# A transformer layer on one core: who takes the experts' tiles out of PSUM, who weighs them and who adds them

### What does this kernel compute?

```python
h = layernorm(x)
q, k, v = (split_heads(h @ w.T * s + b) for ...)
x = x + (softmax(q @ k.T / sqrt(8)) @ v).merge_heads() @ w_o.T * s_o + b_o
h = layernorm(x)
gate_probs = softmax(h @ gate_w.T + gate_b)              # 10 choices, 2 of them null
weights, selected = top_k(gate_probs, 2)
combine_w = ...                                          # (tokens, 8), the two weights normalised
expert_out = einsum('td,edh->teh', h, expert_w) + expert_b
out = x + einsum('te,teh->th', combine_w, expert_out)
```

### What was edited?

In every batch but the last all eight expert tiles are in ring A. ScalarE copies each, unweighed, into e_out. GpSimd multiplies the 128x1024 of one t in place by combine_w, then adds as before. In the last batch e0a and e0b go this way, and e1a to e3b stay in ring D; VectorE adds each of their 24 experts to y by one fused multiply and add out of PSUM.

```diff
--- before.py
+++ after.py
@@ -27,6 +27,7 @@
 W_DMAS = 5
 POOL_SETUP = 7
 LOADS = 12
+MIX_STEPS = 5
 NA, ND = 3, 4
 NPROBS = 12
 MAX_ROW, MAX_STEP = 6, 16
@@ -39,11 +40,11 @@
 
 
 TASKS = (
-    (3, "e2a", -2, "D"), (6, "ctx1", -1, "D"), (9, "rows1", 0, "A"), (10, "e2b", -2, "D"), (12, "ctx_t", -1, "A"),
+    (3, "e2a", -2, "A"), (6, "ctx1", -1, "D"), (9, "rows1", 0, "A"), (10, "e2b", -2, "A"), (12, "ctx_t", -1, "A"),
     (14, "v", 1, "D"), (16, "proj", -1, "D"), (20, "xn_t", 2, "A"), (21, "rows2", 0, "A"), (23, "q", 2, "A"),
-    (26, "xn2_t", -1, "A"), (27, "k", 2, "A"), (30, "logits", -1, "D"), (34, "e3a", -2, "D"), (38, "ctx0", 0, "D"),
-    (41, "rows3", 0, "A"), (43, "e3b", -2, "A"), (48, "e0a", -1, "D"), (52, "e0b", -1, "A"), (53, "rows0", 1, "A"),
-    (58, "e1a", -1, "D"), (62, "e1b", -1, "A"),
+    (26, "xn2_t", -1, "A"), (27, "k", 2, "A"), (30, "logits", -1, "D"), (34, "e3a", -2, "A"), (38, "ctx0", 0, "D"),
+    (41, "rows3", 0, "A"), (43, "e3b", -2, "A"), (48, "e0a", -1, "A"), (52, "e0b", -1, "A"), (53, "rows0", 1, "A"),
+    (58, "e1a", -1, "A"), (62, "e1b", -1, "A"),
 )
 
 EARLY = {"xn_t": 60, "q": 61, "k": 62}
@@ -88,7 +89,10 @@
 
     def ring_places():
 
-        ring_of = {name: ring for _, name, _, ring in TASKS}
+        def ring_of(name, b):
+            if b == B - 1 and name[0] == "e" and name[1] in "123":
+                return "D"
+            return next(ring for _, other, _, ring in TASKS if other == name)
         a_place, d_place = {}, {}
         for body in BODIES:
             for s in range(SLOTS):
@@ -97,7 +101,7 @@
                 for u in maxima_at(body, s):
                     d_place["s", u] = len(d_place)
                 for name, b in tasks_at(body, s):
-                    place = a_place if ring_of[name] == "A" else d_place
+                    place = a_place if ring_of(name, b) == "A" else d_place
                     place[name, b] = len(place)
         return a_place, d_place
 
@@ -182,15 +186,14 @@
         true_w = sb("true_w", [P, QT, NE])
         chosen = sb("chosen", [P, QT, NE])
         combine_w = sb("combine_w", [P, 2, QT, NE])
-        prod = sb("prod", [P, 2, NE, P])
+        e_out = sb("e_out", [P, 2, NE, P])
...
         eb_parts = sb("eb_parts", [1, 3, NE * P], BF16)
         sum4 = sb("sum4", [P, 4, P])
         sum2 = sb("sum2", [P, 2, P])
         sum1 = sb("sum1", [P, P])
-        last_sum4, last_sum2, last_sum1 = sb("last_sum4", [P, 4, P]), sb("last_sum2", [P, 2, P]), sb("last_sum1", [P, P])
         y = sb("y", [P, QT, P])
 
         w_loaded = sem("w_loaded")
@@ -255,15 +258,6 @@
         def d_tile(name, b):
             return d_bank[d_at[name, b] % ND]
 
...
         def loads_upto(b):
 
             return LOADS * (b + 1) + max(0, b - 1)
@@ -273,19 +267,6 @@
 
         def e_of(name):
             return int(name[1]), "ab".index(name[2])
-
-        def weigh_operands(eng, b, name):
-
-            t, half = e_of(name)
-            if t >= 2:
-                if b == B - 1 and t == 3:
-                    eng.wait_ge(last_mixed, 4)
-                else:
-                    wait(eng, mixed, 16 * b + 4 * (t - 1))
-            elif b > 0:
-                wait(eng, mixed, 16 * (b - 1) + 4 * (t + 3))
-            four = slice(NE // 2 * half, NE // 2 * (half + 1))
-            return e_tile(name, b)[:, :], combine_w[:, b % 2, t, four], prod[:, t % 2, four, :]
 
         def split_qk(eng, b, n, rest):
 
@@ -297,16 +278,6 @@
             eng.wait_ge(qk_split[n], 4 * b + 3)
             eng.tensor_tensor(qk_parts[:, n, 2, :], rest[:, :], qk_parts[:, n, 1, :],
                               ALU.subtract).then_inc(qk_split[n], 1)
-
-        def mix(eng, b, t, sums, steps, n):
-            four, two, one = sums
-            eng.tensor_tensor(four[:, :, :], prod[:, t % 2, 0:4, :], prod[:, t % 2, 4:8, :], ALU.add).then_inc(steps, 1)
-            eng.wait_ge(steps, n + 1)
-            eng.tensor_tensor(two[:, :, :], four[:, 0:2, :], four[:, 2:4, :], ALU.add).then_inc(steps, 1)
-            eng.wait_ge(steps, n + 2)
-            eng.tensor_tensor(one[:, :], two[:, 0, :], two[:, 1, :], ALU.add).then_inc(steps, 1)
-            eng.wait_ge(steps, n + 3)
-            eng.tensor_tensor(y[:, t, :], one[:, :], x1[:, b % 2, t, :], ALU.add).then_inc(steps, 1)
 
         @block.sync
         def _(sync):
@@ -360,10 +331,11 @@
                 b = body - 2
                 if 0 <= b < B:
                     if b == B - 1:
-                        sync.wait_ge(last_mixed, 8)
-                        sync.wait_ge(mixed, 16 * b + 8)
+                        for t in range(1, QT):
+                            d_taken(sync, f"e{t}b", b)
+                        sync.wait_ge(mixed, MIX_STEPS * (QT * b + 1))
                     else:
-                        sync.wait_ge(mixed, 16 * (b + 1))
+                        sync.wait_ge(mixed, MIX_STEPS * QT * (b + 1))
                     sync.dma_start(out_v[:, b, :], y[:, :, :].rearrange("p t d -> p (t d)")).then_inc(y_free, 16)
                 if 0 <= body + 1 < B:
                     put_max_rows(body + 1, 0)
@@ -422,6 +394,26 @@
                 a_made(pool, "xn_t", b - 1)
                 pool.tensor_tensor(xn[:, :, :], x_centred[:, :, :], per_token(rstd[:, QT * b:QT * b + QT]), ALU.mult)\
                     .then_inc(xn_ready, 1)
+
+            def mix(b, t):
+
+                n = MIX_STEPS * (QT * b + t)
+                of = e_out[:, t % 2, :, :]
+                a_taken(pool, f"e{t}a", b)
+                a_taken(pool, f"e{t}b", b)
+                pool.wait_ge(gate, GATE_STEPS * (b + 1))
+                pool.tensor_tensor(of, of, combine_w[:, b % 2, t, :].unsqueeze(2).to_broadcast([P, NE, P]), ALU.mult)\
+                    .then_inc(mixed, 1)
+                pool.wait_ge(mixed, n + 1)
+                pool.tensor_tensor(sum4[:, :, :], of[:, 0:4, :], of[:, 4:8, :], ALU.add).then_inc(mixed, 1)
+                pool.wait_ge(mixed, n + 2)
+                pool.tensor_tensor(sum2[:, :, :], sum4[:, 0:2, :], sum4[:, 2:4, :], ALU.add).then_inc(mixed, 1)
+                pool.wait_ge(mixed, n + 3)
+                pool.tensor_tensor(sum1[:, :], sum2[:, 0, :], sum2[:, 1, :], ALU.add).then_inc(mixed, 1)
+                pool.wait_ge(mixed, n + 4)
+                if t == 0:
+                    wait(pool, y_free, 16 * b)
+                pool.tensor_tensor(y[:, t, :], sum1[:, :], x1[:, b % 2, t, :], ALU.add).then_inc(mixed, 1)
 
             def normalise2(b):
                 pool.wait_ge(ln2, 3 * b + 2)
@@ -480,13 +472,8 @@
                     if name.startswith("mix"):
                         t = int(name[-1])
                         b = body - 1 if t < 2 else body - 2
-                        if 0 <= b < B - 1 or b == B - 1 and t % 2 == 0:
-                            n = 16 * b + (2 * t if b == B - 1 else 4 * t)
-                            e_taken(pool, f"e{t}a", b)
-                            e_taken(pool, f"e{t}b", b)
-                            if t == 0:
-                                wait(pool, y_free, 16 * b)
-                            mix(pool, b, t, (sum4, sum2, sum1), mixed, n)
+                        if 0 <= b < B - 1 or b == B - 1 and t == 0:
+                            mix(b, t)
 
         @block.scalar
         def _(act):
@@ -526,12 +513,10 @@
                     act.activation(qk_full[:, n, :], bank[:, :], ACT.Identity,
                                    scale=qk_scale[:, n:n + 1], bias=qk_bias[:, n:n + 1]).then_inc(a_done, 1)
                 else:
-                    act.wait_ge(gate, GATE_STEPS * (b + 1))
-                    a_made(act, name, b)
-                    bank, w, result = weigh_operands(act, b, name)
-                    for e in range(NE // 2):
-                        last = act.activation(result[:, e, :], bank[:, P * e:P * e + P], ACT.Copy, scale=w[:, e:e + 1])
-                    last.then_inc(a_done, 1)
+                    t, half = e_of(name)
+                    if b > 0 or t > 1:
+                        act.wait_ge(mixed, MIX_STEPS * (QT * b + t - 1))
+                    take(b, name, e_out[:, t % 2, 4 * half:4 * half + 4, :].rearrange("p e d -> p (e d)"), bank[:, :])
 
             act.wait_ge(pool_setup, POOL_SETUP)
             act.activation(table_warm[:, :], neg_half[:, 0:QT], ACT.Exp)
@@ -635,7 +620,7 @@
                                     ALU.mult).then_inc(d_done, 1)
                 elif name == "proj":
                     dve.wait_ge(xb_ready, b + 1)
-                    wait(dve, mixed, 16 * (b - 1))
+                    wait(dve, mixed, MIX_STEPS * QT * (b - 1))
                     V.scalar_tensor_tensor(
                         out=x1[:, b % 2, :, :].rearrange("p t d -> p (t d)"), in0=bank[:, :],
                         scalar=scales[:, 3:4], in1=x_bias[:, :, :].rearrange("p t d -> p (t d)"),
@@ -645,11 +630,24 @@
                         dve.wait_ge(gate, GATE_STEPS * b)
```

(48 more changed lines are left out.)

### Where does the old version spend its time?

How to read it: one execution, slowest core, us unless ns; L and a number is a source line. 1 busy time by engine, 2 the same in 40 slices (tenths; PEclk the granted TensorE clock), 3 DMA queues, 4 the chain that set the end, 5 groups by cost and what they waited for, 6 DMA issues and landing times.

```text
span 556.6 us, 8387 instructions
## 1 busy us (share of the span) xinstructions
PE 470.0 (84%) x2779; PEld 153.3 (28%) x2806; DVE 449.8 (81%) x949; ACT 350.1 (63%) x708; POOL 241.0 (43%) x383
## 2 busy tenths in 40 slices
PE   6189988897999888997999889997899789989783
PEld 4012321331223222432233222322232222322341
DVE  5996889889888887989788878989789978960357
ACT  2003788777677757676677666785777757777312
POOL 3954360262256424482266335472252233404525
PEclk8556999999999989999999989999999989999978
DMA  6402100400030002200040003100040000000001
GB/s 232 114 0 75 42 3 4 120 1 2 2 103 20 1 20 58 65 2 12 10 121 2 2 20 83 40 1 21 7 114 4 2 20 1 4 1 22 0 0 38
DMA packets 17954, 19.37 MB, mean 35 GB/s; under 512 B 2292, under 2 KB 15476, under 8 KB 17912
## 3 DMA queue, kind: packets, MB, share of 16 engines
q1 hardware_dynamic: 17912, 18.84, 12.0%
HBM read 3.23 MB, written 2.10 MB: 10 GB/s over the span
## 4 chain that ended last, share of the span: by engine, by line
PE 55%; DVE 23%; ACT 14%; issue 5%; DMA 1%; SPq 0%; another core or an unknown queue 0%; POOL 0%; ACTq 0%; DVEq 0%; POOLq 0%
PE pv_bank L834 18%; PE a_bank L812 11%; DVE neg_max L615 10%; ACT probs L545 8%; PE d_bank L821 6%; PE d_bank L891 5%; ACT prod L533 3%; PE a_bank L858 3%; PE a_bank L891 2%; ACT max_rows L503 2%; PE d_bank L887 2%; PE d_bank L878 1%; PE d_bank L862 1%; DMA w_exp<-experts 1%; PE d_bank L868 1%
## 5 line engine op out<-in xcount | busy, mean ns | idle before, releaser
L615 DVE TENSOR_REDUCE neg_max<-d_bank 128x1 f32<-128x512 f32 x512 | 326.1, 683 | 43.2 <-PE d_bank L821 40.8
L545 ACT ACTIVATE probs<-a_bank 128x512 f32<-128x512 f32 x512 | 278.3, 598 | 103.0 <-PE a_bank L812 101.5
L821 PE MATMUL d_bank<-k_rows,q_rows 64*128 64x512 bf16 x512 | 172.8, 400 | 27.2 <-DVE neg_max L615 13.3
L812 PE MATMUL a_bank<-q_rows,k_rows 64*128 64x512 bf16 x512 | 164.2, 387 | 16.2 <-ACT prod L533 4.5
L834 PE MATMUL pv_bank<-probs,v_ones 128*32 128x512 f32 x1024 | 137.9, 610 | 17.3 <-ACT probs L545 7.9
L303 POOL TENSOR_TENSOR sum<-prod 128x512 f32<-128x512 f32 x30 | 38.1, 1270 | 171.9 <-ACT prod L533 122.9
L812 PEld LDWEIGHTS a_bank<-q_rows,k_rows 64*128 64x128 bf16 x512 | 37.8, 94 | 180.8 <-ACT probs L545 126.4
L651 DVE TENSOR_TENSOR prod<-d_bank,combine_w 128x512 f32<-128x512 f32 x40 | 27.3, 690 | 35.9 <-PE d_bank L893 16.5
L821 PEld LDWEIGHTS d_bank<-k_rows,q_rows 64*128 64x128 bf16 x512 | 37.8, 94 | 47.4 <-DVE neg_max L615 32.1
L891 PE MATMUL d_bank<-w_exp,xn_t 128*128 128x512 f32 x80 | 48.1, 685 | 1.0 <-DVE neg_max L615 1.0
L503 ACT COPY max_rows<-a_bank 16x512 bf16<-16x512 bf16 x32 | 18.4, 575 | 40.7 <-PE a_bank L851 40.7
(11 more groups left out here) (123 smaller groups left out, 434.5 us busy)
## 6 DMA issues: line engine op xcount, KB each, us to landing
q_rows<-qk_parts SPq DMA_DIRECT2D x48, 128.0 KB
k_rows<-qk_parts SPq DMA_DIRECT2D x48, 128.0 KB
x_all<-x SPq DMA_DIRECT2D x8, 256.0 KB, 6.1
layer_out<-y SPq DMA_DIRECT2D x8, 256.0 KB, 2.0
w_exp<-experts SPq DMA_DIRECT2D x1, 512.0 KB
q_rows<-max_rows SPq DMA_DIRECT2D x32, 16.0 KB
q_rows<-zero_rows SPq DMA_DIRECT2D x6, 64.0 KB
vec_all<-vectors SPq DMA_DIRECT2D x1, 327.0 KB
```

The source lines that it names most:

```text
L545: act.activation(probs[:, a % NPROBS, :], a_tile("st", a)[:, :], ACT.Exp).then_inc(a_done, 1)
L615: V.reduce_max(neg_max[:, n % 2, t, c:c + 1], d_tile("s", u)[:, :], AX_X, negate=True)\
L812: T_.matmul(a_tile("st", a)[:, :], k_rows[b % 2][strip, pair, keys], q_rows[b % 2][strip, pair, :], start=True, stop=True).then_inc(a_fill ...
L821: T_.matmul(d_tile("s", u)[:, :], q_rows[b % 2][strip, pair, queries], k_rows[b % 2][strip, pair, :], start=True, stop=True).then_inc(d_fi ...
```

### What were the times without the change?

| what | value |
|---|---|
| TensorE busy | 470.0 us (84%), mean granted clock 0.944 |
| VectorE busy | 449.8 us (81%) |
| ScalarE busy | 350.1 us (63%) |
| GpSimd busy | 241.0 us (43%) |
| ScalarE weighs one expert (L533), 96 times | 27.3 us busy; four in a row take 1.14 us |
| ScalarE copies a 128x512 tile out of a_bank (L503, xn_t) | 593 ns |
| last stretch, 535 to 557 us: busy TensorE, VectorE, ScalarE, GpSimd | 12.23, 15.71, 4.66, 9.54 us |
| VectorE's last combine_w (L726) | starts at 543.07 us, takes 0.24 us |

### Did it help?

New time over old: 1.0269, so slower.

The changed kernel takes 571.11 us in the median (567.66 to 572.84, four runs), the kernel before 555.48 us (555.03 to 556.81, four runs). The ratio is 1.0269 with an interval of 1.0218 to 1.0321: 2.7% slower.

A forecast was written before the change was run, and what follows sets the result against it. The prediction took TensorE to set the pace in attention, held up at times by VectorE's maxima. It summed 555.7 - 5 (attention) + 1 (end) = 551.7 us, 8 in 10 between 545.5 and 557.0.

The forecast's parts named there:

- VectorE's relief, 5 us off: Attention: VectorE loses five weighings, 3.45 us a batch; TensorE's 12.7 us waiting for maxima sheds under half, 5 us off.
- the one about GpSimd: Attention: GpSimd, 43% busy, has room for products of an estimated 2.54 us, 10 us a batch; buffers free in time.
- the strongest way to slower: Attention: GpSimd's long products delay gate steps, maxima, no gain; end: fused steps 0.45 us each, 2.9 us more; 559.5 us.
- The end, 1.1 us on: Last batch: y released late, then 24 fused steps, together 7.9 us; VectorE ends at 555.3 instead of 554.2, 1.1 us lost.
- the prediction's 1.9 us: End: GpSimd's product ahead of batch 6's last sums releases y at 547.4 instead of 545.46, 1.9 us later.

### Why was the prediction wrong?

The prediction was 551.7 us, as 5 us off in attention and 1.1 us on at the end. The kernel took 571.11 us, 15.6 us more than the kernel before. Here attention is the stretch from the first projection's step on VectorE to the eighth's, and the end is what follows. In the two profiles attention grew by 9.8 us and the end by 4.0 us, and what lies before them shrank by 1.5 us (112.2 to 110.7 us): 12.3 us together. The other 3.3 us lie in the difference between the profiled executions and the medians.

**The main cause.** GpSimd's product for the fourth tile of a batch (t = 3) starts just as VectorE does the last steps of the next batch's gate, and such a step stands still until it ends: the gate step `chosen` took 1.79 us instead of 0.18 us. The maxima behind them come late, TensorE waits 3.3 us for one in five batches (1.4 us before), and around the end of each such wait it falls to the 1.2 GHz level, three times for 6.8 us and twice for 3.4 us. When GpSimd's product was made to wait for those gate steps and nothing else was changed, the changed kernel took 547.5 us instead of 571.1. When the kernel before got the same product and nothing else, it went from 556.2 to 567.2 us. When only the additions of the kernel before, for the same tile, were made to wait for the gate steps, it took 546.3 us. Both directions show the same cause.

**VectorE's relief, 5 us off: right in kind and nearly in size, but given back.** With this collision taken out of both kernels by such a wait, attention takes 399.3 us with the change and 403.2 us without it, 3.9 us less. Each figure is from one profiled execution. The collisions cost the changed kernel 24.6 us of attention (423.9 less 399.3) and the kernel before 10.9 us (414.1 less 403.2). The change adds 13.7 us of collisions and takes 3.9 us off, which makes up the 9.8 us.

**The step that failed** was the one about GpSimd: that at 43% busy it has room and its buffers come free before they are wanted, so that its products cost the sum nothing. It had room (51% busy after), and its buffers were late by little: in 105 to 465 us ScalarE waited 2.9 us in all for GpSimd's last addition before it could copy, and TensorE's waits for these copies came to 2.5 us. Neither was the question. What counts is what VectorE does while GpSimd works. The sum held no term for it, where the runs show 13.7 us. I named it only as the strongest way to slower, at 559.5 us, with the assumption that it would eat the 5 us and no more. The profile of before had the warning: the gate's denominator, a step of 128x4, took 1.03 us in the median of its eight executions and 0.16 us at the least, and at 383.68 us it began 0.25 us behind a GpSimd addition of 1.27 us. A product in front of that addition makes the stretch longer, and earlier: it now meets one step more.

The Trainium skill, page "SBUF — State Buffer", section "SBUF: two separate sides", says that a GpSimd instruction that reads SBUF and a VectorE instruction with two SBUF inputs take one shared pair of ports in turn, whole instruction by whole instruction. The traces here agree: 0.18 us of work took 1.79 us under a product of 1.90 us, and the gate step true_w, which started in the same moment as an addition, took 0.19 us while the addition took 1.32 us instead of 1.27 us. By that rule the product would have had to be read against every VectorE step with two SBUF inputs, and the sum would have had this term.

**The lower clock** was missing from the sum altogether. In 165 to 465 us the changed kernel was granted 0.95 and the kernel before 0.98. The stretches at the lower level are 27.2 us in the one (three of 6.8 and two of 3.4) and 10.2 us in the other (three of 3.4). Without the collision it was 1.00 in both kernels. How the 24.6 us divide between the five waits themselves and the slow stretches behind them was not measured apart: no run kept the one without the other. An estimate from these numbers: five waits that shrink from 3.3 to at most 0.8 us give some 12.5 us, and 27.2 us at half speed cost at most 13.6 us, so the two are of like size.

**The end, 1.1 us on: right in its mechanism, too small.** The profiles show 4.0 us. The store of batch 6 did release y late: VectorE stood idle 3.95 us before its first fused step (one expert multiplied and added to y), and with a tile of its own for the last batch the end shortened by 3.8 us. The release came 1.8 us later behind combine_w than before (3.95 us against 2.15), close to the prediction's 1.9 us. That is in part luck: the prediction had the product at 2.54 us and an earlier start of some 0.6 us for it, while it took 1.90 us and began no earlier against combine_w (3.28 us ahead of its end, 3.25 us before). And a fused step took 0.38 us with its gap where the prediction had 0.33 us, so 24 took 9.2 us instead of 7.9: from combine_w to VectorE's last step it was 10.9 us before and 13.1 us after, 2.2 us more. Another 2.3 us were not in the sum: a product for an earlier tile stood in GpSimd's queue in front of rstd, and from the last projection's step to the start of the normalised tile VectorE took 6.1 us instead of 3.9 us. The gate, 7.9 us instead of 9.1, gave 1.2 us back; it would have given more had a product and an addition not stretched its last steps to 1.66 us and 1.12 us. In both profiles TensorE was at the 1.2 GHz level for 6.8 us around the last gate. Small differences make up the rest.

### What carries over to other kernels?

Before work moves to GpSimd, list the VectorE instructions that will run beside it and read two operands from SBUF: here such steps stood still for nearly the whole of a GpSimd instruction, and short steps in a chain that TensorE depends on suffer most. Spare time on an engine says nothing about this. In a profile, look for one line whose executions differ severalfold (0.16 and 1.03 us here) and see what GpSimd did then. A wait that puts GpSimd's work behind the chain took 23.6 us off the changed kernel and 9.9 us off the one before.

### What did the runs show of the hardware?

- In the changed kernel each of the five waits of 3.32 us had a stretch at a granted clock of 0.50 around its end or behind it, of 6.8 or 3.4 us. In the kernel before three of the five waits of 1.43 us had one of 3.4 us, and the granted clock over 165 to 465 us was 0.98. In both kernels with the added wait, where no wait for a maximum was over 0.8 us, no slow stretch came in these 300 us.
- Whether a VectorE step stands still under a GpSimd instruction goes with where its operands lie. The maxima, which read PSUM, took 682 ns before and 683 ns after (the longest of 512 took 693 and 695 ns), and seven fused steps with one operand in PSUM and one in SBUF took 2.74 us with a GpSimd product beside them and without one. A tensor_scalar with a single SBUF input was stretched, though: in the last batch var_eps took 0.17 us before and 0.69 us after, where it ended at 537.41 us and GpSimd's addition at 537.38 us. In attention it took 0.65 to 0.66 us in the mean in both kernels.
- GpSimd's product of 1024 elements a partition with a broadcast weight took 1.90 us, 1.85 ns an element, and its addition of 512 elements 1.27 us, 2.48 ns an element. Doubling the addition had given 2.54 us.
